# A fused decoder layer: later cross scores in other PSUM banks, and another order of the last tiles, where self-attention drains

**Profiler page.** The page is one execution under the profiler, slowest core; times in us unless marked ns, Lnnn a source line. Parts: engine busy times, 40 slices in busy tenths (PEclk is TensorE's granted clock), DMA queues, the critical chain, the costliest instruction groups (busy, mean ns, idle before and its releaser), DMA issues.

```text
span 435.0 us, 15190 instructions
## 1 busy us (share of the span) xinstructions
PE 401.6 (92%) x6188; PEld 270.0 (62%) x6188; DVE 293.5 (67%) x616; ACT 247.0 (57%) x575; POOL 196.7 (45%) x323
## 2 busy tenths in 40 slices
PE   6689998999999887889999999999999999999997
PEld 3346665676666564666777667767666554554575
DVE  1667888788987784767777777777656324249572
ACT  2336676666645433777777787768657564434400
POOL 7646776667664602325455665545313322133200
PEclk9969999999999999999999999999989999999999
DMA  5800025521310000444555455545432000000022
GB/s 180 289 12 15 28 60 164 174 89 36 101 38 2 9 5 2 129 122 145 157 156 156 143 154 158 163 124 157 141 104 64 9 28 2 2 0 0 2 96 97
DMA packets 45915, 38.20 MB, mean 88 GB/s; under 512 B 5270, under 2 KB 38934, under 8 KB 45846
## 3 DMA queue, kind: packets, MB, share of 16 engines
q1 hardware_dynamic: 45846, 37.23, 28.1%
HBM read 21.41 MB, written 15.73 MB: 85 GB/s over the span
## 4 chain that ended last, share of the span: by engine, by line
PE 41%; SPq 6%; ACT 5%; DMA 3%; DVE 3%; issue 2%; POOL 1%; DVEq 0%; POOLq 0%; ACTq 0%
PE b_ps_o L836 8%; PE b_ps_s L1379 4%; SPq L667 4%; PE b_ps_s L1387 4%; PE b_ps_s L815 3%; DMA stack<-top_rows 3%; PE b_ps_t L815 2%; PE b_ps_s L1539 2%; ACT b_prob L1082 2%; PE b_ps_s L823 2%; PE b_ps_t L823 2%; PE b_ps_b L929 2%; SPq L638 1%; PE b_ps_o L966 1%; PE b_ps_c L1539 1%
## 5 line engine op out<-in xcount | busy, mean ns | idle before, releaser
L1136 DVE TENSOR_REDUCE b_top<-b_ps_s 128x2 f32<-128x384 f32 (+1 forms) x192 | 108.8, 592 | 46.2 <-PE b_ps_s L823 44.5
L1082 ACT ACTIVATE b_prob<-b_ps_t 128x384 f32<-128x384 f32 (+1 forms) x192 | 98.6, 532 | 54.4 <-PE b_ps_t L823 54.0
L823 PE MATMUL b_ps_s<-stack 48*64 48x128 bf16 (+1 forms) x1024 | 62.3, 230 | 0.0
L823 PE MATMUL b_ps_t<-stack 51*64 51x128 bf16 (+1 forms) x1024 | 60.6, 229 | 0.0
L823 PEld LDWEIGHTS b_ps_t<-stack 51*64 51x64 bf16 x1024 | 47.8, 107 | 0.0
L823 PEld LDWEIGHTS b_ps_s<-stack 48*64 48x64 bf16 x1024 | 46.1, 107 | 0.1
L836 PE MATMUL b_ps_o<-b_prob,b_v_bd 128*32 128x192 f32 (+1 forms) x1024 | 42.5, 308 | 0.0
L815 PE MATMUL b_ps_s<-band_in,identb 64*64 64x256 bf16 x256 | 34.9, 286 | 6.3 <-DVE prob L408 3.0
L815 PE MATMUL b_ps_t<-band_in,identb 64*64 64x256 bf16 x256 | 34.4, 288 | 3.7 <-DMA stack<-top_rows 2.9
L803 POOL TENSOR_TENSOR g_vare<-g_mv,consts 128x1 f32<-128x1 f32 x16 | 3.4, 212 | 75.0 <-DVE g_mv L1205 75.0
L293 PE MATMUL b_ps_a<-consts,zT 128*128 128x512 f32 x64 | 33.8, 655 | 1.3 <-ACT qkT L362 0.8
(11 more groups left out here) (194 smaller groups left out, 947.8 us busy)
## 6 DMA issues: line engine op xcount, KB each, us to landing
stack<-qk_terms SPq DMA_DIRECT2D x128, 96.0 KB, 2.3
qk_terms<-split SPq DMA_DIRECT2D x32, 192.0 KB, 2.5
qk_terms<-split SPq DMA_DIRECT2D x32, 128.0 KB, 2.1
consts<-in_consts SPq DMA_DIRECT2D x4, 630.5 KB, 4.9
xres<-in_x SPq DMA_DIRECT2D x16, 128.0 KB, 2.2
qk_terms<-split SPq DMA_DIRECT2D x32, 64.0 KB, 1.8
enc<-in_ctx SPq DMA_DIRECT2D x16, 128.0 KB, 2.2
out<-b_prob SPq DMA_DIRECT2D x8, 256.0 KB, 2.1
```

The lines of the kernel that those rows point to most:

```text
L823: m = pe.matmul(ps[64 * x:64 * x + 64, col:col + w], left[r, s, at, 64 * kb:64 * kb + 64], right[r, s, at, tok:tok + w], start=False, stop ...
L1082: nc.scalar.activation(prob[:, n, START[b]:START[b] + COLS[b]], ps_t[u % 2][:, 0:COLS[b]], ACT.Exp, scale=float(D2) ** -0.5).then_inc(exp_ ...
L1136: nc.vector.tensor_reduce(dst, src, AX.X, ALU.max).then_inc(max_done, 1)
```

**Old kernel.**

| what | value |
| --- | --- |
| median of 3 runs | 438.62 us (434.6 to 443.34) |
| profiled execution's own time | 436.79 us |
| span of the profiled execution | 435.0 us |
| TensorE busy | 401.6 us (92%) |
| VectorE / ScalarE / GpSimd busy | 293.5 / 247.0 / 196.7 us |
| mean granted TensorE clock | 0.984 of full |
| TensorE busy, 140 to 150 us | 9.80 of 10 us |
| TensorE busy, 150 to 160 us | 6.79 of 10 us |
| TensorE busy, 160 to 170 us | 8.07 of 10 us |

**Task.**

```python
x = x + self_attention(layernorm(x), ...)          # (32, 64, 256), 16 heads of 16
x = x + ctx_attention(layernorm(x), ctx, ...)      # seen as 256 tokens of 64 features, 8 heads, band of 64
x = x + experts(layernorm(x), ...)                 # 12 experts, the best 2 of each token, with a capacity
...
attn = jnp.einsum('bhqd,bhkd->bhqk', q, k) * scaling
probs = jax.nn.softmax(attn, axis=-1)
out = jnp.einsum('bhqk,bhkd->bhqd', probs, v)
```

**Patch.** From pair 7 on, the cross scores go to `ps_a` and `ps_b` instead of the two banks of `ps_s`, and VectorE reads their maxima there. Pairs 7 to 11 are done in steps 17, 18, 18, 19, 19 instead of 17, 17, 18, 18, 19. In step 18 TensorE does tile 15's scores first of all. In step 19 the copy of tile 14's transposed result, its output product and its addition to `xres` come after tile 15's work in that step on ScalarE, TensorE and VectorE (on TensorE after the product with the values).

```diff
+        def products(i, t, s):
+            pe.wait_ge(attT_copied, i + 1)
+            if live(t, 2):
+                pe.wait_ge(v_copied, t - 1)
+            else:
+                want(pe, x1_done, i)
+            for ch in range(2):
+                m = pe.matmul(ps_v[:, 0:D], attT[:, ch, :], c["wo"][:, ch, :], start=(ch == 0), stop=(ch == 1))
+            m.then_inc(y_done, 1)
+        def scores(i, t, s):
+            ahead("tensor", pe, t, "scores free")
+            pe.wait_ge(masked, i + 1)
+            want(pe, sub_done, i)
...
         def body(t, turn, s0):
+            if t == TILES + 2:
+                scores(t - 3, t, (s0 - 3) % SLOTS)
...
+            if live(t, 3) and t < TILES + 2:
+                scores(t - 3, t, (s0 - 3) % SLOTS)
             if t <= TILES:
                 pe.wait_ge(zT_copied, t)
             ahead("tensor", pe, t, "project")
+            if live(t, 5) and t != TILES + 3:
+                products(t - 5, t, (s0 - 5) % SLOTS)
...
             if t in SCORED:
-                pe.wait_ge(sub_done, min(t - 2, TILES))
+                if SCORED[t] < OTHER_BANKS:
+                    pe.wait_ge(sub_done, min(t - 2, TILES))
+                else:
+                    pe.wait_ge(qkT_copied, TILES)
                 ahead("tensor", pe, t, "scores")
             if live(t, 4):
...
                 m.then_inc(o_done, 1)
+            if t == TILES + 3:
+                products(t - 5, t, (s0 - 5) % SLOTS)
...
-            if live(t, 5):
+            if live(t, 5) and t != TILES + 3:
                 i, s = t - 5, (s0 - 5) % SLOTS
                 act.wait_ge(attT_done, i + 1)
...
                     nc.scalar.copy(probT[:, 4 * half:4 * half + 4, :].rearrange("p h t -> p (h t)"), ps_pT[:, half, :]).then_inc(pT_copied, 1)
+            if t == TILES + 3:
+                i, s = t - 5, (s0 - 5) % SLOTS
+                act.wait_ge(attT_done, i + 1)
+                want(act, y_done, i)
+                nc.scalar.copy(attT[:, :, :].rearrange("p c t -> p (c t)"), ps_o[:, 0:2 * P]).then_inc(attT_copied, 1)
...
-            if live(t, 5):
+            if live(t, 5) and t != TILES + 3:
                 i = t - 5
                 dve.wait_ge(y_done, i + 1)
...
                 nc.vector.tensor_tensor(out_bias[:], ps_o[:, 0:D], c["ob"][:], ALU.add).then_inc(bias_done, 1)
+            if t == TILES + 3:
+                i = t - 5
+                dve.wait_ge(y_done, i + 1)
+                dve.wait_ge(xb_done, i + 1)
+                nc.vector.tensor_tensor(xres[:, i, :], ps_v[:, 0:D], xres[:, i, :], ALU.add).then_inc(x1_done, 1)
             ahead("vector", dve, t, "late maxima")
...
-SCORED = {10: 0, 11: 1, 12: 2, 13: 3, 14: 4, 15: 5, 16: 6, 17: 7, 18: 9, 19: 11}
-SCORED_LATE = {17: 8, 18: 10}
+SCORED = {10: 0, 11: 1, 12: 2, 13: 3, 14: 4, 15: 5, 16: 6, 17: 7, 18: 8, 19: 10}
+SCORED_LATE = {18: 9, 19: 11}
+OTHER_BANKS = 7
...
+    def pair_banks(j):
+        return ps_s if j < OTHER_BANKS else [ps_a, ps_b]
...
+            if j == OTHER_BANKS:
+                pe.wait_ge(topT_copied, 1)
             want(pe, max_done, BOTH * i + u)
             for k in range(2):
-                mask(ps_s[k], b + k)
+                mask(pair_banks(j)[k], b + k)
             for k in range(len(bank_units(b))):
                 for odd in range(2):
-                    m = score(n, b + odd, k, s, ps_s[odd], stack[0], stack[1], ROWS)
+                    m = score(n, b + odd, k, s, pair_banks(j)[odd], stack[0], stack[1], ROWS)
...
-                pairs = [j for at in (SCORED, SCORED_LATE) for before, j in at.items() if before < t]
+                pairs = [j for at in (SCORED, SCORED_LATE) for before, j in at.items() if before < t and j < OTHER_BANKS]
...
-        def maxima(i, s, u):
+        def maxima(i, s, u, banks=ps_s):
...
-                maxima(i, i % SLOTS, u + k)
+                maxima(i, i % SLOTS, u + k, pair_banks(j))
```

More of the change, by code:

```diff
@@ L220, in _ @@
         pe.wait_ge(loaded[0], 16)
+        def products(i, t, s):
[11 more added lines that the diff above has]
+            want(pe, sub_done, i)
+            for ch in range(2):
+                for g, b in ((0, 0), (1, 0), (0, 1), (1, 1)):
+                    r = slice(64 * g, 64 * g + 64)
+                    m = pe.matmul(ps_s[64 * b:64 * b + 64, g, D * ch:D * (ch + 1)].rearrange("p (h k) -> p h k", k=SEQ),
+                                  qkT[r, s, ch, 64 * b:64 * b + 64], kTm[r, s, ch, :, 64 * b:64 * b + 64],
+                                  start=True, stop=True)
+            m.then_inc(s_done, 1)
         def body(t, turn, s0):
+            if t == TILES + 2:
+                scores(t - 3, t, (s0 - 3) % SLOTS)
             if live(t, 4):
@@ L1132, in maxima @@
             if b < 4:
-                dst, src = top[:, s, b % 2, n, b // 2, 1:3], ps_s[b % 2][:, 0:2 * W_IN].rearrange("p (u w) -> p u w", u=2)
+                dst, src = top[:, s, b % 2, n, b // 2, 1:3], banks[b % 2][:, 0:2 * W_IN].rearrange("p (u w) -> p u w", u=2)
             else:
-                dst, src = top[:, s, b % 2, n, :, 0:KB:3], ps_s[b % 2].rearrange("p (a e w) -> p a e w", a=2, e=2)
+                dst, src = top[:, s, b % 2, n, :, 0:KB:3], banks[b % 2][:, 0:2 * D].rearrange("p (a e w) -> p a e w", a=2, e=2)
             nc.vector.tensor_reduce(dst, src, AX.X, ALU.max).then_inc(max_done, 1)
```

**Forecast.** The bound was the chain of waits among TensorE, VectorE and ScalarE ending self-attention. Removed waits and moved work, replayed together, end tile 15's last addition 4.5 us sooner, which should come off the whole time: 434.5 us, range 430 to 438.5.

**Outcome.** New time over old: 0.989, so faster.

With the change the kernel took 429.54 us in the median of four runs (427.2 to 430.72), beside 438.27 us (434.6 to 443.34) before, where a fourth run has joined the three of the table above. The comparison leaves disturbed runs out and gives a ratio of 0.989, with a 95% interval of 0.985 to 0.993: 1.1%, or 4.8 us of 438.27, and by the interval 3.0 to 6.7 us. The runs of one kernel differ by several microseconds, so what follows is read from the traces, where the changed stretch can be measured by itself.

What follows compares the result with a forecast made beforehand.

Steps and rivals of the forecast that it cites:

- tile 15's scores start: End of self-attention: pair 8 leaves the step before these scores, so they start near 152.6 instead of 156.01 us.
- tile 15's transposes start: End of self-attention: tile 15's subtraction ends near 157.0 instead of 159.7 us, its transposes start near 159.2 instead of 161.70.
- its product with the values starts: Tile 15's, no longer behind tile 14's transposed copy, output product and pair 11: near 161.4 instead of 166.36 us.
- its last addition ends: Tile 15's, by replaying the engines' orders: near 166.4 instead of 170.92 us, 4.5 us sooner.
- two waits of TensorE: Pair 7 waited 1.42 us for tile 14's subtraction, pair 9 1.55 us for tile 15's; the other banks remove both.
- the forecast range: Whole kernel time: 430 to 438.5 us, with 434.5 us expected; within 2% had a chance of 0.86.
- 19.4 to 20.3 us forecast: Drain with the other banks and old order, 1 to 1.9 us shorter than before; rival without a chance given: 16.3 to 17.

**Why the prediction was right.**

The main cause: in the last steps of self-attention TensorE waits less. From the maximum over tile 14's scores to the start of the second stage (the drain) the kernel needed 21.27 us before and 16.49 us after, and of these 4.78 us 3.29 us are time in which TensorE had no matmul. The other 1.49 us are matmuls that ran at a granted clock of 0.50 (1.2 GHz) before and at 1.00 after. All engines enter the second stage together, and it took no longer than before (262.41 against 263.79 us), so the gain reached the whole time: a ratio of 0.989 (0.985 to 0.993), 4.8 us, where a gain of about 4 us had been forecast. That 4.8 us agrees with the drain to a tenth is in part luck, since the interval leaves 3.0 to 6.7 us.

Point by point, in microseconds from the maximum over tile 14's scores:

| step | before | forecast | after |
| --- | --- | --- | --- |
| tile 15's scores start | 6.07 | 2.66 | 2.63 |
| tile 15's transposes start | 11.76 | 9.26 | 8.88 |
| its product with the values starts | 16.42 | 11.46 | 11.13 |
| its last addition ends | 20.98 | 16.46 | 16.20 |

The forecast of these steps, a replay of the engines' orders with the measured durations, held to 0.4 us at every step: the same instructions run after the change, in another order, and the clock did not fall among them.

What was mis-sized is the sum of 4 us: the replay gave 4.5, and a part of it was taken off because a fall of the clock after new gaps might cost up to 1.5 us. The clock did not fall in this drain; it had fallen in the one before, and that loss of 1.49 us went away.

The prediction began with two waits of TensorE, 1.42 us for the subtraction of tile 14 and 1.55 us for that of tile 15, and put the end of both down to the other banks. The time came out, but the runs divide it otherwise. With the other banks and the old order the drain took 21.49 us and the kernel 435.25 us (0.996, 0.992 to 1.000): pair 8 still stood in the same step as pair 7 and waited 1.18 us for VectorE's maxima of it, and the clock fell. With the new order and all pairs in the old banks the drain took 17.99 us: the wait for tile 14's subtraction was still there (1.42 us), that for tile 15's was gone. So the order alone ends the second wait, and the banks, which add 1.50 us to it, give about the first.

In all the order gives 3.28 us, of which 15.38 - 13.91 = 1.47 us is the clock. Counted as time in which TensorE has no matmul, the order takes it from 5.89 to 4.08 us and the banks from there to 2.60 us: 1.81 and 1.48 us, not far apart. Within the order, moving the pairs one place later gave 0.5 us of waiting when done alone; doing tile 15's scores first is worth 1.71 us in the changed kernel, and putting tile 14's output product behind tile 15's product with the values only 0.37 us. These parts don't add up singly, since each uses time that another frees.

That the low clock of the kernel before went away does not look like the chance of one execution: the mean granted clock of a whole run was 0.969 to 0.988 in 21 runs of the kernel before and 0.991 to 0.996 in the four of the changed one. Where in those runs it fell they don't show, and what brings a fall stays open. With TensorE's two long waits filled with matmuls whose result is not used the clock stayed at 1.00 in the drain, yet fell to 0.50 for the first 8 us of the second stage, and the time stayed as it was (1.002, 0.998 to 1.005). And with only the pairs moved the waits of 1.42 and 1.54 us were both still there, and the clock did not fall. The 3.29 us of waiting are counted without it. The Trainium skill (TensorE: Matmul & The Clock Gate, "What's actually happening") says that the number of matmuls at the low clock varies from run to run of the same kernel. The runs here agree as far as they go: with the other banks and the old order the mean granted clock was 0.976 to 0.996 over ten runs; none of them counts the matmuls.

The medians lie 8.7 us apart, more than the drain gives, and the median after is 0.5 us below the forecast range. The rest is put down to the spread of the runs, which is not shown singly: 21 later runs of the kernel before had a median of 436.48 us (431.79 to 442.69), and of the 7.7 us between the two profiles 1.54 us arose before the first changed instruction and 1.38 us in the unchanged second stage.

The Trainium skill (PSUM — Partial Sum Buffer, "Summary: rules for kernel authors") advises another bank for matmuls while one is being read. The traces agree only in part: with the order changed the other banks gave 1.50 us. With the old order the drain got no shorter; TensorE was 0.80 us less without a matmul (5.09 against 5.89), and the lower clock used that up.

**What to carry to other kernels.**

In the drain of a software pipeline, look first at which chain ends last and start its next step as soon as its inputs are there; free buffers help little where the next user then waits for something else, here for the maxima of the pair before it in the same step. Where instructions are only moved, a replay of each engine's order with durations from the trace forecast a stretch to some tenths of a microsecond here, as long as the granted clock did not fall: with the other banks and the old order it fell, and 19.4 to 20.3 us forecast became 21.49. Judge a gain of 1% by the length of the changed stretch in the trace, since the spans also differ where nothing was changed.

**What the hardware showed that was not expected.**

Filling waits with matmuls whose result isn't used did not get the clock back for the kernel: the drain ran at 1.00, and the 8 us behind it at 0.50. With the other banks and the old order the granted clock was 0.85 over the drain and 0.76 in the 8 us behind it, though TensorE had less time without work in its drain (21.49 - 16.40 = 5.09 us) than with the pairs moved alone (5.35 us), where it stayed at 1.00. Nor does the longest single wait part them: it was 1.28 us with the other banks alone, 1.55 us in the kernel before, where the clock fell too, and 1.54 us with the pairs moved alone. So in these executions, one of each kernel, neither the sum of the idle time in the drain nor its longest wait tells whether the clock falls.
